# Earlier weight sums, two GpSimd waits, and low-part products last within a tile

## The chip, the cores and the metric

The kernel runs on one core of one Trainium2 chip. The metric is the device time of the whole program in microseconds (us); lower is better. TensorE multiplies matrices, VectorE (DVE), ScalarE (ACT) and GpSimd (POOL) work on elements, and SyncE (SP) issues most DMAs. Each engine runs its own instruction list strictly in order, and the engines wait for one another on semaphores.

## The reference

Four layers run one after the other on `x` of shape (64, 16, 8, 1024). Each layer normalises over groups, multiplies with a 1024 x 1024 matrix, gates, cuts small values to zero and adds the result to `x`:

```python
def _L0_conv_ref(coeffs, W, b, threshold):
    gate = jax.nn.sigmoid(jnp.einsum('bcnd,ed->bcne', coeffs, W) + b)
    gated = coeffs * gate
    return jnp.where(jnp.abs(gated) < threshold, jnp.float32(0.0), gated)

def _gn(v, G=32, eps=1e-5):
    g = v.reshape(B_, H_, W_, G, C_ // G)
    m = jnp.mean(g, axis=(1, 2, 4), keepdims=True)
    s = jnp.var(g, axis=(1, 2, 4), keepdims=True)
    return ((g - m) / jnp.sqrt(s + eps)).reshape(v.shape)

x = x + _L0_conv_ref(_gn(x), L0_conv_W, L0_conv_b, L0_conv_threshold)   # layer 0; layers 1 to 3 alike
```

## The kernel before

**Tiling.** A layer has 16 blocks of 512 rows, and two blocks together are a step: 8 steps a layer, 32 in all, numbered 0 to 31. The normalised rows of a step and the weights are each cut into 2 x 2 quarters, so that a step is a product of 2 x 2 block matrices. Steps 1 to 31 form it from 7 products (phases 0 to 6: A11_B11, A12_B21, S2_T2, S1_T1, S3_T3, S4_B22, A22_T4), some of them of sums and differences of quarters. Step 0 uses 8 plain products (`FIRST_PHASES`, i = 0 to 7), since the combined weights are not there yet. Each product has 4 tiles (e = 0 to 3), one PSUM bank each.

**Precision.** Every f32 operand is split into an f16 high part and an f16 low part. ScalarE writes a high part (`n_hi` L671 and L677, `w_hi` or `split_hi` L722). The low part is the difference: for rows `n_lo` on VectorE (L882, L876) or GpSimd (L1033, L1039), for weights `w_lo` or `split_lo` on VectorE (L918). A tile is 12 matmuls of 128 x 128 by 128 x 512: for each of 4 k-slices high x high, high weight x low row, low weight x high row (L530 and L556). Before the first tile of a product (e = 0) TensorE waits for the row low part of pair 0 ahead of matmul 0, and for that of pair 1 ahead of matmul 6, since a pair is two k-slices.

**The order by hand.** A step has 14 slots, two a phase. Each engine has its own loop over slots, and tables at the top of the file say which slot issues what: `HIGH_SLOT` and `LOW_SLOT` for row splits, `T_SLOT` for the row combinations t1 to t4 on GpSimd (L1049 to L1071), `POST_SLOT` for the chain behind a finished product (sigmoid on ScalarE L636, gating on VectorE L819, magnitude on ScalarE L644, keeping on VectorE L826, adding to `x` by a GpSimd DMA L1027). In slot 6 GpSimd issues low part (S3_T3, 0) and then t4; in slot 7 low part (S3_T3, 1), then the next step's t1, then coefficients of the normalisation (L1010 to L1018, which wait for VectorE's L848); in slot 8 the second t1; in slot 9 low part (S4_B22, 1).

**Next layer's weights.** The four rows of weight quarters (e = 0 to 3) of each of layers 1 to 3 are prepared while the layer before runs, one in every two steps: 12 preparations. A preparation loads two pieces into `landed` (L458), ScalarE sums their magnitudes (`sum_piece`, L702, dumping into `split_hi` and `split_lo`), TensorE spreads the sums over partitions (`spread_sums`, L542, waiting for them), VectorE makes a scale (L890 to L904), and four parts follow: ScalarE high (L722), VectorE low (L918), SyncE stores, with GpSimd combining pieces in between (`combine`, orders 0 to 3: L1081, L1085, L1088, L1092). Slots of `PREP` count from the start of an even step, so slot 15 is slot 1 and slot 19 slot 5 of the odd step behind it: there VectorE has the low parts 1 and 2, and slot 15 is where GpSimd has combine order 2. The first preparation (layer 1, e = 0) has its own table, `FIRST_PREP`, in steps 0 and 1: load in slot 1, sums in slots 6 and 7, scale in slot 8. Its spread stands ahead of product i = 5 of step 0 (L572 to L574), behind a wait for the kept values of C21, and product i = 6 waits for VectorE's maximum of it (L576, `w_max`, L890).

Of the kernel before, what the change touches and what calls it, by code (L numbers as in the profile page):

```python
# [6 lines left out]
P = 128  # L7
# [28 lines left out]
QUARTER = 4  # L36
# [59 lines left out]
LOW_WEIGHT_SLOT = [8, SLOTS + 1, SLOTS + 5, SLOTS + 8]  # L96
STORE_WEIGHT_SLOT = [9, SLOTS + 2, SLOTS + 6, SLOTS + 9]
LOAD_WEIGHT_SLOT = -5
FIRST_PREP = {"load": [1], "sum": [6, 7], "scale": [8], "combine": [13, 14, 15, 18], "high": [12, 14, 17, 21],
              "low": [13, 15, 19, 22], "store": [14, 16, 20, 23]}  # L100
PREP = {"load": [LOAD_WEIGHT_SLOT], "sum": SUM_WEIGHT_SLOT, "scale": [SCALE_WEIGHT_SLOT], "combine": COMBINE_SLOT,
        "high": HIGH_WEIGHT_SLOT, "low": LOW_WEIGHT_SLOT, "store": STORE_WEIGHT_SLOT}
# [13 lines left out]
def build(nc, x_dram, w_dram, b_dram, thr_dram, w_split, out_dram):  # L116
# [6 lines left out]
    with ExitStack() as ctx:  # L123
# [392 lines left out]

        @block.tensor
        def _(pe):
            def tile(step, phase, e):
                layer = step // layer_steps  # L520
                quarter = (PHASES * step + phase) % N_RING
                for k in range(QUARTER):
                    if e == 0 and k % 2 == 0:
                        wait_low(pe, step, phase, k // 2)
                    if step == 1 and k == 0 and phase in (S2_T2, S1_T1, S3_T3, S4_B22):
                        pe.wait_ge(w_lo_ready, weights_done(0, e, {S2_T2: 2, S4_B22: 2, S3_T3: 3, S1_T1: 4}[phase]))
                    if e == 0 and k == 0 and step % layer_steps == 0 and layer > 0:
                        pe.wait_ge(w_reloaded[0][phase], 16 * layer)
                        pe.wait_ge(w_reloaded[1][phase], 16 * layer)
                    for w, n in ((w_hi, n_hi), (w_hi, n_lo), (w_lo, n_hi)):  # L530
                        last = nc.tensor.matmul(  # L531
                            banks[:, bank(step, phase, e // 2).start + e % 2, :],
                            w[:, phase, e, k * P:(k + 1) * P], n[:, quarter, k, :],
                            start=(k == 0 and w is w_hi and n is n_hi), stop=(k == QUARTER - 1 and w is w_lo))
                last.then_inc(products, 1)

            def spread_sums(layer, e):
# [9 lines left out]
            def first_tile(i, e):  # L547

                phase, quarter = FIRST_PHASES[i]
                bank_of = (1 - i // 2 % 2) * QUARTER + e  # L550
                for k in range(QUARTER):
                    if e == 0 and k % 2 == 0:
                        wait_first_low(pe, quarter, k // 2)
                    if i < 4 and k == 0:
                        pe.wait_ge(w_lo_ready, weights_done(0, e, i // 2))
                    for w, n in ((w_hi, n_hi), (w_hi, n_lo), (w_lo, n_hi)):  # L556
                        last = nc.tensor.matmul(
                            banks[:, bank_of, :], w[:, phase, e, k * P:(k + 1) * P], n[:, FIRST_RING[quarter], k, :],
                            start=(i % 2 == 0 and k == 0 and w is w_hi and n is n_hi),
                            stop=(i % 2 == 1 and k == QUARTER - 1 and w is w_lo))  # L560
                last.then_inc(products, 1)

            pe.wait_ge(identity_ready, 2)
# [440 lines left out]
        def _(pool):  # L1004
# [68 lines left out]
            def combine(layer, e, order):  # L1073
                n = prep_index(layer, e)
                low, high = landing(layer, e, 0), landing(layer, e, 1)
                a11, a12, a21, a22 = low[:, 0, :], low[:, 1, :], high[:, 0, :], high[:, 1, :]
                if order == 0:
                    if layer == 0:
                        pool.wait_ge(w_lo_ready, weights_done(0, e, 1))
                    pool.wait_ge(w_summed, 2 * n + 2)  # L1080
                    nc.gpsimd.tensor_tensor(a21, a21, a22, ALU.add).then_inc(w_combined, 1)  # L1081
                elif order == 1:
                    pool.wait_ge(w_combined, done_before(layer, e, 1))
                    pool.wait_ge(w_lo_ready, weights_done(layer, e, 0))
                    nc.gpsimd.tensor_tensor(a11, a21, a11, ALU.subtract).then_inc(w_combined, 1)  # L1085
                elif order == 2:
                    pool.wait_ge(w_combined, done_before(layer, e, 2))
                    nc.gpsimd.tensor_tensor(a12, a12, a11, ALU.subtract).then_inc(w_combined, 1)  # L1088
                else:
                    pool.wait_ge(w_combined, done_before(layer, e, 2))  # L1090
                    pool.wait_ge(w_lo_ready, weights_done(layer, e, 1))
                    nc.gpsimd.tensor_tensor(a22, a22, a11, ALU.subtract).then_inc(w_combined, 1)  # L1092
# [18 lines left out]
            for slot in range(-SLOTS, SLOTS * steps + 2):  # L1111
# [3 lines left out]
                        low_part(*split)  # L1115
                for split in first_in_slot(slot, {(B12, 0): 1, (B12, 1): 2, (B22, 0): 4, (B22, 1): 5}):
                    first_low_part(*split)
                for at, t, b in t_of(slot):
                    if t == T1:
                        t1(at, b)  # L1120
                    if t == T2:
                        t2(at, b)
                    if t == T3:
                        t3(at, b)
                    if t == T4:
                        t4(at, b)
# [42 lines left out]
```

## Time and profile before

| | us |
|---|---|
| median of 3 runs | 2423.44 |
| lowest and highest | 2423.09, 2425.31 |
| the profiled execution | 2419.88 |
| its span, first to last instruction | 2418.3 |
| TensorE matmul busy in the span | 2347.5 (97%) |
| VectorE, ScalarE, GpSimd busy | 2030.6, 1975.6, 1855.6 |

The profile is of one execution. A matmul is shown 0.38 us long but the next one starts 0.216 us after it, so an idle time printed in front of a matmul is 0.16 us shorter than what the stall added to the distance of two matmuls.

### The profile page before, as it was taken

What the parts mean: (1) busy time and instruction counts of PE and PEld (TensorE: products, weight loads), DVE (VectorE), ACT (ScalarE), POOL (GpSimd) and SP (SyncE); (2) the same over time, 40 slices, a digit from 0 to 9 for tenths busy, and PEclk for the clock granted to TensorE, in tenths of its full rate; (3) what the DMA queues carried; (4) which work ended last, traced back from release to release, by engine and by line L of the source; (5) the groups of instructions that cost most, each with busy time, mean ns of one, the idle gap of its engine ahead of it and who ended that gap; (6) DMA issues with size and microseconds to landing.
All of it is one profiled execution on the core that took longest, in us unless ns stands there. A gap on an engine that the chain in (4) does not pass through costs nothing. (4 is left out here: it accounts for less than half of the span.)

```text
span 2418.3 us, 32812 instructions
## 1 busy us (share of the span) xinstructions
PE 2347.5 (97%) x10864; PEld 1065.9 (44%) x10864; DVE 2030.6 (84%) x2681; ACT 1975.6 (82%) x3422; POOL 1855.6 (77%) x1401
## 2 busy tenths in 40 slices
PE   6899999999999999999999999999999999999997
PEld 3344444444444444444444444444444444444443
DVE  8798998989889898898988989899897787877764
ACT  6879788788797889888788887988878977877963
POOL 3778778787787877788778787877878777778763
PEclk9999999999999999999999999999999999999998
DMA  5668686678976778766997767878688767667755
GB/s 209 161 168 203 169 213 168 188 205 216 288 192 176 190 192 210 198 179 163 259 270 197 203 157 207 205 178 210 172 246 234 201 157 183 157 153 196 183 113 131
DMA packets 244203, 465.66 MB, mean 193 GB/s; under 512 B 16448, under 2 KB 37952, under 8 KB 244032
## 3 DMA queue, kind: packets, MB, share of 16 engines
q1 hardware_dynamic: 174400, 329.32, 38.6%
q0 software_dynamic: 69632, 134.23, 34.0%
q8 instruction: 86, 1.41, 0.2%
q14 instruction: 85, 0.70, 0.1%
HBM read 307.25 MB, written 156.24 MB: 192 GB/s over the span
## 5 line engine op out<-in xcount | busy, mean ns | idle before, releaser
L531 PE MATMUL banks<-n_hi,w_hi 128*128 128x512 f16 x3472 | 1316.0, 379 | 22.1 <-POOL n_lo L1033 22.1
L531 PE MATMUL banks<-n_lo,w_hi 128*128 128x512 f16 x3472 | 1315.9, 379 | 0.0
L531 PE MATMUL banks<-n_hi,w_lo 128*128 128x512 f16 x3472 | 1315.9, 379 | 0.0
L654 ACT ACTIVATE n<-xs,coef 128x128 f32<-128x128 f32 x2016 | 837.9, 499 | 65.0 <-DVE coef L856 65.0
L636 ACT ACTIVATE banks<-banks,bias,z_scale 128x512 f32<-128x512 f32 x512 | 361.1, 741 | 262.5 <-DVE banks L784 251.6
L531 PEld LDWEIGHTS banks<-n_hi,w_hi 128*128 128x128 f16 x3472 | 339.7, 98 | 435.3 <-POOL n_lo L1033 28.5
L531 PEld LDWEIGHTS banks<-n_hi,w_lo 128*128 128x128 f16 x3472 | 339.7, 98 | 409.7
L531 PEld LDWEIGHTS banks<-n_lo,w_hi 128*128 128x128 f16 x3472 | 339.7, 98 | 407.0
L826 DVE SCALAR_TENSOR_TENSOR gated<-banks,threshold,gated 128x1024 f32<-128x1024 f32 x256 | 328.4, 1283 | 123.1 <-ACT banks L644 120.4
L1027 POOL DMA_DIRECT2D gated<-out_t x192 | 235.7, 1227 | 205.8 <-DVE gated L826 201.8
L837 DVE BATCH_NORM_STATS2 stats<-xs 128x6 f32<-128x256 f32 x1024 | 353.7, 413 | 11.2 <-DMA xs<-x_t 5.9
L819 DVE SCALAR_TENSOR_TENSOR gated<-banks,n 128x1024 f32<-128x1024 f32 x256 | 307.8, 1203 | 27.9 <-ACT banks L636 17.4
L644 ACT ACTIVATE banks<-gated 128x1024 f32<-128x1024 f32 x256 | 260.8, 1019 | 84.4 <-DVE gated L819 84.4
L1033 POOL TENSOR_TENSOR n_lo<-t_b,n_hi 128x1024 f16<-128x1024 f32 x124 | 286.9, 2314 | 33.9 <-ACT n_hi L671 33.9
L1033 POOL TENSOR_TENSOR n_lo<-n,n_hi 128x1024 f16<-128x1024 f32 x93 | 235.7, 2535 | 0.0
L1033 POOL TENSOR_TENSOR n_lo<-t_a,n_hi 128x1024 f16<-128x1024 f32 x93 | 227.8, 2450 | 0.0
L918 DVE SCALAR_TENSOR_TENSOR split_lo<-landed,w_scale,split_hi 128x1024 f16<-128x1024 f32 (+1 forms) x48 | 216.0, 4500 | 1.7 <-ACT w_hi L722 1.7
L671 ACT ACTIVATE n_hi<-n 128x1024 f16<-128x1024 f32 x186 | 195.5, 1052 | 2.7 <-PE banks L531 2.7
L784 DVE TENSOR_TENSOR banks<-u_sum,banks 128x1024 f32<-128x1024 f32 x124 | 151.2, 1219 | 52.5 <-PE banks L531 52.5
L784 DVE TENSOR_TENSOR u_sum<-u_sum,banks 128x1024 f32<-128x1024 f32 x124 | 150.3, 1212 | 40.4 <-PE banks L531 40.4
L1010 POOL TENSOR_TENSOR group_stats<-group_stats,eps 128x1 f32<-128x1 f32 x128 | 41.5, 325 | 183.3 <-DVE group_stats L848 182.9
L1059 POOL TENSOR_TENSOR t_b<-n,t_a 128x1024 f32<-128x1024 f32 x62 | 149.3, 2408 | 23.2 <-ACT n L654 23.1
(96 smaller groups left out, 2108.8 us busy)
## 6 DMA issues: line engine op xcount, KB each, us to landing
out_t<-gated SPq DMA_DIRECT2D x256, 512.0 KB, 6.1
xs<-out_t SPq DMA_DIRECT2D x192, 512.0 KB, 6.1
gated<-out_t POOLq DMA_DIRECT2D x192, 512.0 KB, 7.1
xs<-x_t SPq DMA_DIRECT2D x64, 512.0 KB, 6.0
gated<-x_t POOLq DMA_DIRECT2D x64, 512.0 KB, 7.4
landed<-w_t SPq DMA_DIRECT2D x24, 512.0 KB, 4.6
w_split<-split_hi SPq DMA_DIRECT2D x84, 128.0 KB, 4.8
w_split<-split_lo SPq DMA_DIRECT2D x84, 128.0 KB, 2.1
```

The source lines that it names most:

```text
L531: last = nc.tensor.matmul(banks[:, bank(step, phase, e // 2).start + e % 2, :], w[:, phase, e, k * P:(k + 1) * P], n[:, quarter, k, :], st ...
L636: last = nc.scalar.activation(z, z, ACT.Sigmoid, bias=bias[:, layer, QUARTER * half + e:QUARTER * half + e + 1], scale=z_scale[:, layer, e ...
L644: nc.scalar.activation(z_of(step, post), gated[:, n % GATED_RING, :, :], ACT.Abs).then_inc(magnitudes, 1)
L654: last = nc.scalar.activation(of_sample(to, s), of_sample(src, s), ACT.Identity, scale=coef[:, b % 2, 0, col:col + 1], bias=coef[:, b % 2, ...
L671: nc.scalar.activation(n_hi[:, q % N_RING, 2 * pair:2 * pair + 2, :], src, ACT.Copy).then_inc(hi_ready, 1)
L784: nc.vector.tensor_tensor(product if to is None else to[:, rows, :], saved[:, rows, :], product, ALU.add).then_inc(ready, 1)
L819: nc.vector.scalar_tensor_tensor(out=gated[:, n % GATED_RING, :, :], in0=z_of(step, post), scalar=1.0 / X_SCALE, in1=normed(post_quarter(p ...
L826: nc.vector.scalar_tensor_tensor(out=gated[:, n % GATED_RING, :, :], in0=z_of(step, post), scalar=threshold[:, layer:layer + 1], in1=gated ...
L837: last = nc.vector.bn_stats(stats[:, :, col:col + 2].rearrange("p v s -> p s v"), half)
L918: nc.vector.scalar_tensor_tensor(out=lo, in0=src, scalar=w_scale[:, n % (2 * QUARTER):n % (2 * QUARTER) + 1], in1=hi, op0=ALU.mult, op1=AL ...
L1027: nc.gpsimd.dma_start(gated[:, r, :, :], src[blk + c, chunk:chunk + 2].rearrange("a p n -> p a n"), accum_op=ALU.add).then_inc(summed[r], 16)
L1033: nc.gpsimd.tensor_tensor(n_lo[:, q, rows, :], low_source(step, phase, pair), n_hi[:, q, rows, :], ALU.subtract).then_inc(lo_pool, 1)
```

## The change

Four edits. `FIRST_PREP` loads the two pieces of layer 1's first weights ahead of SyncE's first slot and has ScalarE sum them in slots 1 and 2. Inside every tile TensorE does three passes over the four k-slices: high x high, low weight x high row, high weight x low row; it waits for row high parts ahead of the first pass and for row low parts ahead of matmuls 8 and 10, and the waits for weights are split in the same way. GpSimd waits in `combine` order 2 for VectorE's low part 1 (layers 1 to 3). And in the slot behind VectorE's low part 2, after its own row low parts, GpSimd waits for that part.

```diff
--- before.py
+++ after.py
@@ -96,7 +96,7 @@
 LOW_WEIGHT_SLOT = [8, SLOTS + 1, SLOTS + 5, SLOTS + 8]
 STORE_WEIGHT_SLOT = [9, SLOTS + 2, SLOTS + 6, SLOTS + 9]
 LOAD_WEIGHT_SLOT = -5
-FIRST_PREP = {"load": [1], "sum": [6, 7], "scale": [8], "combine": [13, 14, 15, 18], "high": [12, 14, 17, 21],
+FIRST_PREP = {"load": [-SLOTS], "sum": [1, 2], "scale": [8], "combine": [13, 14, 15, 18], "high": [12, 14, 17, 21],
               "low": [13, 15, 19, 22], "store": [14, 16, 20, 23]}
 PREP = {"load": [LOAD_WEIGHT_SLOT], "sum": SUM_WEIGHT_SLOT, "scale": [SCALE_WEIGHT_SLOT], "combine": COMBINE_SLOT,
         "high": HIGH_WEIGHT_SLOT, "low": LOW_WEIGHT_SLOT, "store": STORE_WEIGHT_SLOT}
@@ -516,22 +516,26 @@
 
         @block.tensor
         def _(pe):
+            passes = [(w, n, k) for w, n in ((w_hi, n_hi), (w_lo, n_hi), (w_hi, n_lo)) for k in range(QUARTER)]
+
             def tile(step, phase, e):
                 layer = step // layer_steps
                 quarter = (PHASES * step + phase) % N_RING
-                for k in range(QUARTER):
-                    if e == 0 and k % 2 == 0:
-                        wait_low(pe, step, phase, k // 2)
-                    if step == 1 and k == 0 and phase in (S2_T2, S1_T1, S3_T3, S4_B22):
+
+                for w, n, k in passes:
+                    if e == 0 and k % 2 == 0 and w is w_hi:
+                        if n is n_hi:
+                            pe.wait_ge(hi_ready, split_pair(step, phase, k // 2))
+                        else:
+                            wait_low(pe, step, phase, k // 2)
+                    if step == 1 and k == 0 and w is w_hi and n is n_hi and phase in (S2_T2, S1_T1, S3_T3, S4_B22):
                         pe.wait_ge(w_lo_ready, weights_done(0, e, {S2_T2: 2, S4_B22: 2, S3_T3: 3, S1_T1: 4}[phase]))
-                    if e == 0 and k == 0 and step % layer_steps == 0 and layer > 0:
-                        pe.wait_ge(w_reloaded[0][phase], 16 * layer)
-                        pe.wait_ge(w_reloaded[1][phase], 16 * layer)
-                    for w, n in ((w_hi, n_hi), (w_hi, n_lo), (w_lo, n_hi)):
-                        last = nc.tensor.matmul(
-                            banks[:, bank(step, phase, e // 2).start + e % 2, :],
-                            w[:, phase, e, k * P:(k + 1) * P], n[:, quarter, k, :],
-                            start=(k == 0 and w is w_hi and n is n_hi), stop=(k == QUARTER - 1 and w is w_lo))
+                    if e == 0 and k == 0 and n is n_hi and step % layer_steps == 0 and layer > 0:
+                        pe.wait_ge(w_reloaded[0 if w is w_hi else 1][phase], 16 * layer)
+                    last = nc.tensor.matmul(
+                        banks[:, bank(step, phase, e // 2).start + e % 2, :],
+                        w[:, phase, e, k * P:(k + 1) * P], n[:, quarter, k, :],
+                        start=(k == 0 and w is w_hi and n is n_hi), stop=(k == QUARTER - 1 and n is n_lo))
                 last.then_inc(products, 1)
 
             def spread_sums(layer, e):
@@ -548,16 +552,18 @@
 
                 phase, quarter = FIRST_PHASES[i]
                 bank_of = (1 - i // 2 % 2) * QUARTER + e
-                for k in range(QUARTER):
-                    if e == 0 and k % 2 == 0:
-                        wait_first_low(pe, quarter, k // 2)
-                    if i < 4 and k == 0:
-                        pe.wait_ge(w_lo_ready, weights_done(0, e, i // 2))
-                    for w, n in ((w_hi, n_hi), (w_hi, n_lo), (w_lo, n_hi)):
-                        last = nc.tensor.matmul(
-                            banks[:, bank_of, :], w[:, phase, e, k * P:(k + 1) * P], n[:, FIRST_RING[quarter], k, :],
-                            start=(i % 2 == 0 and k == 0 and w is w_hi and n is n_hi),
-                            stop=(i % 2 == 1 and k == QUARTER - 1 and w is w_lo))
+                for w, n, k in passes:
+                    if e == 0 and k % 2 == 0 and w is w_hi:
+                        if n is n_hi:
+                            pe.wait_ge(hi_ready, first_split_pair(quarter, k // 2))
+                        else:
+                            wait_first_low(pe, quarter, k // 2)
+                    if i < 4 and k == 0 and n is n_hi:
+                        pe.wait_ge(w_hi_ready if w is w_hi else w_lo_ready, weights_done(0, e, i // 2))
+                    last = nc.tensor.matmul(
+                        banks[:, bank_of, :], w[:, phase, e, k * P:(k + 1) * P], n[:, FIRST_RING[quarter], k, :],
+                        start=(i % 2 == 0 and k == 0 and w is w_hi and n is n_hi),
+                        stop=(i % 2 == 1 and k == QUARTER - 1 and n is n_lo))
                 last.then_inc(products, 1)
 
             pe.wait_ge(identity_ready, 2)
@@ -1084,6 +1090,9 @@
                     pool.wait_ge(w_lo_ready, weights_done(layer, e, 0))
                     nc.gpsimd.tensor_tensor(a11, a21, a11, ALU.subtract).then_inc(w_combined, 1)
                 elif order == 2:
+                    if layer > 0:
+
+                        pool.wait_ge(w_lo_ready, weights_done(layer, e, 1))
                     pool.wait_ge(w_combined, done_before(layer, e, 2))
                     nc.gpsimd.tensor_tensor(a12, a12, a11, ALU.subtract).then_inc(w_combined, 1)
                 else:
@@ -1115,6 +1124,10 @@
                         low_part(*split)
                 for split in first_in_slot(slot, {(B12, 0): 1, (B12, 1): 2, (B22, 0): 4, (B22, 1): 5}):
                     first_low_part(*split)
+                for layer, e, part in preps_of(slot - 1, "low"):
+                    if part == 2:
+
+                        pool.wait_ge(w_lo_ready, weights_done(layer, e, part))
                 for at, t, b in t_of(slot):
                     if t == T1:
                         t1(at, b)
```

## Rows read from the trace of the kernel before

**Rows 1.** Windows: stretch, its length, TensorE busy, matmuls, granted clock, DMA.
```profile
83.40:93.60 10.20, 2.95 (x9) 0.50 0.90 193
176.00:186.00 10.00, 6.87 (x32) 1.00 0.52 176
2300.00:2400.00 100.00, 100.00 (x465) 1.00 0.52 111
```

**Rows 2.** Waits of TensorE: whole span, then 200 to 1802 us alone (total, times, longest).
```profile
PE banks L531 <- POOL n_lo L1033: 22.1, 13, 3.1
...
PE banks L531 <- POOL n_lo L1033: 18.6, 11, 2.3
```

**Rows 3.** Timeline of TensorE: start, length, what, idle before and who ended it.
```profile
90.65 1.20 PE L542 MATMUL banks<-identity,w_sum 128*128 128x128 f32 x4 [10.96 <-ACT split_lo L702]
...
180.64 0.39 PE L531 MATMUL banks<-n_hi,w_hi 128*128 128x512 f16 x1 [3.13 <-POOL n_lo L1033]
...
622.86 0.39 PE L531 MATMUL banks<-n_hi,w_hi 128*128 128x512 f16 x1 [1.93 <-POOL n_lo L1033]
```

**Rows 4.** Timeline of VectorE in step 7.
```profile
577.40 4.75 DVE L918 SCALAR_TENSOR_TENSOR split_lo<-landed,w_scale,split_hi 128x1024 f16<-128x1024 f32 x1
...
600.12 10.58 DVE L918 SCALAR_TENSOR_TENSOR split_lo<-landed,w_scale,split_hi 128x1024 f16<-128x1024 f32 x1
```

**Rows 5.** Timeline of GpSimd in step 7.
```profile
577.25 1.72 POOL L1088 TENSOR_TENSOR landed<-landed 128x512 f32<-128x512 f32 x1
...
600.33 2.58 POOL L1033 TENSOR_TENSOR n_lo<-t_a,n_hi 128x1024 f16<-128x1024 f32 x1
...
604.75 2.56 POOL L1033 TENSOR_TENSOR n_lo<-t_a,n_hi 128x1024 f16<-128x1024 f32 x1
606.84 2.76 POOL L1049 TENSOR_TENSOR t_a<-n 128x1024 f32<-128x1024 f32 x1
615.49 0.19 POOL L1010 TENSOR_TENSOR group_stats<-group_stats,eps 128x1 f32<-128x1 f32 x1 [5.88 <-DVE group_stats L848]
...
620.69 2.12 POOL L1033 TENSOR_TENSOR n_lo<-n,n_hi 128x1024 f16<-128x1024 f32 x1
```

**Rows 6.** Groups by form: line, form, count | busy us, mean ns of one | idle before.
```profile
L918 DVE SCALAR_TENSOR_TENSOR split_lo<-landed,w_scale,split_hi 128x1024 f16<-128x1024 f32 x36 | 207.0, 5751 | 1.7 <-ACT w_hi L722 1.7
...
L918 DVE SCALAR_TENSOR_TENSOR w_lo<-u_sum,w_scale,w_hi 128x1024 f16<-128x1024 f32 x3 | 3.8, 1275 | 0.0
```

**Rows 7.** Timeline of ScalarE in step 0.
```profile
58.55 1.03 ACT L644 ACTIVATE banks<-gated 128x1024 f32<-128x1024 f32 x1 [4.49 <-DVE gated L819]
...
63.49 1.03 ACT L644 ACTIVATE banks<-gated 128x1024 f32<-128x1024 f32 x1 [2.58 <-DVE gated L819]
...
89.37 1.04 ACT L702 ACTIVATE split_lo<-landed 128x1024 f16<-128x1024 f32 x1
...
98.07 1.42 ACT L636 ACTIVATE banks<-banks,bias,z_scale 128x512 f32<-128x512 f32 x2 [3.20 <-PE banks L557]
...
118.73 1.42 ACT L636 ACTIVATE banks<-banks,bias,z_scale 128x512 f32<-128x512 f32 x2 [3.23 <-PE banks L557]
```

**Rows 8.** DMA issues: what, queue, count, KB each, median us from issue to landing.
```profile
landed<-w_t SPq DMA_DIRECT2D x24, 512.0 KB, 4.6
```

**Rows 9.** Timeline of VectorE in step 0.
```profile
78.23 1.28 DVE L826 SCALAR_TENSOR_TENSOR gated<-banks,threshold,gated 128x1024 f32<-128x1024 f32 x1 [2.75 <-ACT banks L644]
...
86.34 1.28 DVE L826 SCALAR_TENSOR_TENSOR gated<-banks,threshold,gated 128x1024 f32<-128x1024 f32 x1 [2.02 <-ACT banks L644]
...
93.31 0.36 DVE L890 TENSOR_REDUCE w_max<-banks 128x1 f32<-128x256 f32 x1
...
108.38 1.28 DVE L826 SCALAR_TENSOR_TENSOR gated<-banks,threshold,gated 128x1024 f32<-128x1024 f32 x1 [2.51 <-ACT banks L644]
...
122.37 2.22 DVE L918 SCALAR_TENSOR_TENSOR split_lo<-landed,w_scale,split_hi 128x1024 f16<-128x1024 f32 x1 [1.70 <-ACT w_hi L722]
```

**Rows 10.** Timeline of GpSimd at the start of step 1.
```profile
130.85 1.27 POOL L1085 TENSOR_TENSOR landed<-landed 128x512 f32<-128x512 f32 x1 [1.17 <-DVE w_lo L918]
132.09 2.12 POOL L1033 TENSOR_TENSOR n_lo<-n,n_hi 128x1024 f16<-128x1024 f32 x1
```

## What the change should do to the time

> **What bounds the kernel now.** I read the windows first. In a late stretch TensorE is busy all the time and works on 465 matmuls in 100 us [rows 1]; the first two only reach into the window, so there is one per 0.216 us at full clock; a tile of 12 then takes 2.59 us and a product of 48 matmuls 10.36 us. The kernel has 32 x 12 matmuls in step 0 and 31 x 28 x 12 behind it, 10,800 in all, about 2330 us at that distance, of a span of 2418.3 us. So TensorE is the bound, and only an edit that closes a hole in TensorE's list can gain. Next I read the waits. Three kinds of hole are left besides start and tail. One lies at 79.69 to 90.65 us: the spread of layer 1's first sums waits 10.96 us for ScalarE's second sum [rows 3]. Then 13 waits for a row low part on GpSimd, 22.1 us together; 11 of them, 18.6 us, lie between 200 and 1802 us [rows 2], one in each odd step from 3 to 23. One of 3.13 us is the like of them in step 1 [rows 3], which leaves 22.1 - 18.6 - 3.1 = 0.4 us for the last. A printed idle is 0.16 us short of the loss, so the eleven cost 18.6 + 11 x 0.163 = 20.4 us, that in step 1 3.3 us, the small one 0.5 us.
>
> The timelines of step 7 show why the eleven exist. TensorE stops ahead of matmul 6 of product S4_B22 (pair 1) at 622.86 us [rows 3], released by GpSimd's low part of 620.69 [rows 5]. That stood behind coefficients at 615.49, for which GpSimd had idled 5.88 us, waiting for VectorE [rows 5]. VectorE was late because its low part 2 of the weights, begun at 600.12, took 10.58 us [rows 4]; the same operation takes 1.28 us where GpSimd is quiet [rows 6]. All that time GpSimd ran four operations back to back, the first from 600.33, the last ending at 606.84 + 2.76 = 609.60 [rows 5]; VectorE ended 1.10 us after that, at 610.70. Part 1 has the same habit: 4.75 us instead of 1.28 [rows 4].
>
> **The wait behind low part 2.** GpSimd still runs its low part of 600.33 to 602.91, then stands. If VectorE ends 1.1 us after GpSimd goes quiet, it ends at 604.0, 6.7 us earlier than now. Queued behind the waiting instruction are t4, low part (S3_T3, 1) and t1. Without the stretching they take some 2.4, 2.1 and 2.4 us (the uncrowded low part has 2.12 [rows 5]), so low part (S3_T3, 1) ends at about 608.5 instead of 604.75 + 2.56 = 607.3 [rows 5]. Who waits for that: product S3_T3. Its start is two steps back from the stall: matmul 6 was due at 622.86 - 1.93 - 0.16 = 620.77, so S4_B22 began at 619.47 and S3_T3 at 609.11. It needed pair 1 ahead of matmul 6, at 610.4; with the new order ahead of matmul 10, at 611.3. Slack 2.8 us, so the wait costs nothing; without that cover it would cost its 1.2 us, 12 times. On the other side the coefficients, the second t1 and low part (S4_B22, 1) move forward with VectorE: after t1 at 610.9, coefficients 1.4, t1 2.4, low part 2.1, done by 617 where matmul 10 needs it at 621.6. The eleven holes close, 20.4 us, and step 1's of 3.3 us too.
>
> **The wait in combine order 2.** GpSimd came to L1088 at 577.25, VectorE to part 1 at 577.40 [rows 4, 5]. No trace shows this wait. From below it is a gain: L1088 itself shrinks by the 0.45 us by which it was stretched (1.72 against 1.27 for L1085 [rows 10]). From above it is the whole 4.75 us of part 1 [rows 4]. I take VectorE's quiet 1.28 us, since GpSimd then stands; L1088 begins at about 578.7 and what is behind it (low part (S2_T2, 0), coefficients, low part (S2_T2, 1)) loses about 1 us, while the coefficients' own input comes 3.5 us sooner. Cost nothing.
>
> **The passes.** TensorE issues the same 12 weight loads and matmuls per tile, so their distance stays; its two added waits per product are for high parts, finished before the low parts that it waits for today. The low part of pair 0 is wanted 8 x 0.216 = 1.7 us later, of pair 1 4 x 0.216 = 0.86 us later. Alone, this shortens every stall at pair 1 by up to 0.86 us. At the start the first tile may begin on high parts, a microsecond or so earlier; this is lost again at product 5, which waits for VectorE's kept C21, 78.23 + 1.28 = 79.51 us [rows 9], while TensorE already is there at 79.5 today.
>
> **The sums.** ScalarE idles 4.49 us until 58.55 and 2.58 us until 63.49, both times waiting for VectorE's gating [rows 7]; these gaps follow its work of slots 1 and 2, and two sums of 1.04 us each [rows 7] fit in. The two loads pass the loads of step 1's rows in SyncE's list, which wait for ring slots anyway; a load lands 4.6 us after its issue [rows 8], some 25 us before slot 1. So the spread comes on time: product 5 starts at about 79.5 + 1.0 (the four spread matmuls take 1.20 us [rows 3], overlapping) = 80.6 us, 11 us earlier. What is late next? Product 6 would be due at 80.6 + 10.36 = 90.9 us, but waits for VectorE's maximum, ready at 93.31 + 0.36 = 93.67 [rows 9]. VectorE works from 86.34 up to there without idling, and at 86.34 it had waited for ScalarE, which no longer has the sum ahead of its magnitude and comes 0.94 us sooner. So 92.7: a stall of 1.8 us. A stall of 3.13 us left the clock full [rows 1, 3], where the 10.96 us halved it for 10.24 us [rows 1]; of the nine matmuls in that window five are of product 5, and their 5 x 0.216 = 1.1 us too much goes as well.
>
> Further down I follow the other engines. ScalarE leaves slot 8 some 2 us sooner, and its 3.20 us wait for TensorE at 98.07 [rows 7] is gone; then the handing to and fro with VectorE carries 4.5 us to VectorE's kept C22 at 108.38 [rows 9]. VectorE works without a pause until 120.7, now 116.2. The 3.23 us wait at 118.73 [rows 7] goes as well, so the 1.70 us wait at 122.37 [rows 9] does: part 0 of the weights starts at 116.3, about 6 us earlier. GpSimd's L1085 at 130.85 hangs on VectorE's next weights, so it is at 125.0, and the row low part behind it ends at 132.09 + 2.12 - 5.9 = 128.3 [rows 10]. That is pair 1 of step 1's product A12_B21. TensorE: product 6 at 92.8, step 1 at 113.5, A12_B21 at 123.9, its matmul 10 due at 126.0; it waits to 128.3. Today that matmul starts at 136.2 (back from 180.64: 180.64 - 3.3 - 6 x 0.216 - 4 x 10.36 - 0.5 = 134.1, plus 10 x 0.216). Gain 7.9 us, then 0.5 and 3.3 us for the two stalls further on in step 1.
>
> **The sum.** 7.9 + 0.5 + 3.3 + 20.4 = 32.1 us of the span of 2418.3 us: 2386.2. The profiled execution took 2419.9 us, 1.6 us around its span; the median of the runs shown is 2423.4, 3.6 us above it. I take the gain from the median: 2391.3 us.
>
> **A rule weighed against this.** The rows show VectorE's 10.58 us outlasting four GpSimd operations, ending 1.10 us after the last [rows 4, 5]. The Trainium skill (SBUF — State Buffer, "SBUF: two separate sides") says that the second port pair is an exclusive lock which a GpSimd operation, or a VectorE one with two SBUF inputs, holds "for the whole instruction". By that rule VectorE would lose one GpSimd operation, end near 604.2 already today, and most of the 10.58 us would be its own; the trace does not agree as far as one instruction goes. If the rest is its own, the sum would be that of the third rival, 2437 us.
>
> **The rivals.** (1) The step-0 gain goes elsewhere: the engines behind product 5 don't move, the low part stays at 134.2, and step 1 gains only 136.2 - 134.2 = 2.0 instead of 7.9 us: 2397. For it: VectorE is at work nearly throughout; against it: the three waits of ScalarE and VectorE that vanish. 14%. (2) Standing GpSimd does not free VectorE any sooner overall, and only the order acts: 12 x 0.86 + 0.5 + 7.9 = 18.7 us, 2404.7. Against it: 1.28 us in quiet [rows 6]. 6%. (3) Slower: low part 2 takes its 10.58 us whatever GpSimd does. GpSimd then stands from 602.9 to 610.7, low part (S3_T3, 1) ends at 615.2, and S3_T3, which needs it at 611.3, stalls 3.9 us where S4_B22 stalled 2.1; 12 x 1.8 = 22 us lost against 7.9 + 0.5 gained in steps 0 and 1: 2437. It decides from the point where VectorE's part 2 lasts over 6.7 us (604.0 + 2.8 - 600.1). 4%. (4) The sums do not come earlier, for the loads or for ScalarE's order: 20.4 + 3.3 us, 2399.7. Against it: both gaps. 3%.
>
> **How the numbers follow.** The forecast has 73%; its own range is 2386 to 2396 (the step-0 chain by two or three us either way, the spread of the runs). With rivals 1, 2 and 4 the range is 2384 to 2405, which leaves out rival 3 and a tail. Runs of this kernel tell 0.2%, about 5 us, from no change. Faster 0.94, same 0.02, slower 0.04.
>
> **What would show it.** Right: low parts 1 and 2 at 1.3 to 4 us; no wait of TensorE for GpSimd in odd steps; no wait on the sum at product 5, one of about 2 us on the maximum, one near 128 us. Wrong: part 2 still near 10 us, TensorE waiting at S3_T3, or a matmul distance over 0.216 us.

## The result

The changed kernel takes 2388.65 us against 2423.27 us before, medians of four runs each (2388.53 to 2391.30, and 2422.21 to 2425.31): a ratio of 0.9858, 95% interval 0.9845 to 0.9871. That is 34.6 us faster, where 32.1 were forecast.

The page of the changed kernel, its head and the chain that ended last:

```profile
span 2387.0 us, 32807 instructions
...
PE 2347.9 (98%) x10864; PEld 1067.4 (45%) x10864; DVE 1963.4 (82%) x2681; ACT 1975.5 (83%) x3422; POOL 1858.4 (78%) x1401
...
PE 94%; DVE 3%; POOL 1%; issue 1%; ACT 0%; DMA 0%; POOLq 0%; SPq 0%; ACTq 0%; DVEq 0%
```

TensorE does the same work in a span 31.3 us shorter, and the chain back from the end runs through TensorE for 94% of the span: hardly any hole is left after the start. VectorE's busy time fell by 67 us although it does the same work, so what fell is time in which its instructions were held up. Its long low parts of the weights fell by more, from 207.0 [rows 6] to 84.9 us. Some 47 us came back elsewhere, where TensorE waits for nothing: its row low parts and the short last low parts of the weights take longer (changed kernel, then the kernel before):

```profile
L924 DVE SCALAR_TENSOR_TENSOR split_lo<-landed,w_scale,split_hi 128x1024 f16<-128x1024 f32 x36 | 84.9, 2359 | 0.0
L888 DVE TENSOR_TENSOR n_lo<-n,n_hi 128x1024 f16<-128x1024 f32 x93 | 171.3, 1842 | 0.0
L924 DVE SCALAR_TENSOR_TENSOR split_lo<-landed,w_scale,split_hi 128x512 f16<-128x512 f32 x12 | 29.4, 2454 | 0.0
```

```profile
L882 DVE TENSOR_TENSOR n_lo<-n,n_hi 128x1024 f16<-128x1024 f32 x93 | 144.7, 1556 | 0.0
L918 DVE SCALAR_TENSOR_TENSOR split_lo<-landed,w_scale,split_hi 128x512 f16<-128x512 f32 x12 | 8.9, 746 | 0.0
```

All waits of TensorE in the changed kernel (what waited, for whom, total, times, longest):

```profile
PE banks L546 <- ACT w_lo L708: 11.6, 3, 8.8
PE banks L563 <- ACT n_hi L683: 4.0, 1, 4.0
PE banks L563 <- issue: 3.0, 1, 3.0
PE banks L563 <- DVE w_lo L924: 3.0, 1, 3.0
PE banks L535 <- POOL n_lo L1039: 0.4, 1, 0.4
```

Of the 13 waits for a row low part of [rows 2] one is left, 0.4 us in step 1. The 11 us wait for the sum of [rows 3] is gone; in its place stands a wait of 3.0 us ahead of product 6. The profile names no releaser for that one; the kernel waits there for VectorE's maximum, which ends 0.10 us sooner, at 93.68 us (its row stands further down). The spread, which stood at 90.65, and the two waits in TensorE's timeline, then the windows that answer to [rows 1]:

```profile
79.82 0.61 PE L546 MATMUL banks<-identity,w_sum 128*128 128x128 f32 x4
...
93.78 0.38 PE L563 MATMUL banks<-n_hi,w_hi 128*128 128x512 f16 x1 [3.00 <-issue]
...
129.23 0.39 PE L535 MATMUL banks<-n_lo,w_hi 128*128 128x512 f16 x1 [0.36 <-POOL n_lo L1039]
```

```profile
95.10:98.50 3.40, 3.40 (x10) 0.50 0.25 58
176.00:186.00 10.00, 10.00 (x48) 1.00 0.90 206
2300.00:2360.00 60.00, 60.00 (x279) 1.00 0.45 99
```

The matmul distance is what it was (279 in 60 us, 465 in 100 us before). After the 3.0 us wait the granted clock is at 0.50 (1.2 of 2.4 GHz) from 95.1 to 98.5 us. Step 7 again, VectorE and then GpSimd, answering to [rows 4, 5]:

```profile
562.93 1.27 DVE L924 SCALAR_TENSOR_TENSOR split_lo<-landed,w_scale,split_hi 128x1024 f16<-128x1024 f32 x1
...
583.47 3.89 DVE L924 SCALAR_TENSOR_TENSOR split_lo<-landed,w_scale,split_hi 128x1024 f16<-128x1024 f32 x1
```

```profile
564.29 1.27 POOL L1097 TENSOR_TENSOR landed<-landed 128x512 f32<-128x512 f32 x1 [1.09 <-DVE split_lo L924]
...
583.68 2.59 POOL L1039 TENSOR_TENSOR n_lo<-t_a,n_hi 128x1024 f16<-128x1024 f32 x1
587.44 2.37 POOL L1077 TENSOR_TENSOR t_b<-n,t_b 128x1024 f32<-128x1024 f32 x1 [1.17 <-DVE split_lo L924]
589.76 2.15 POOL L1039 TENSOR_TENSOR n_lo<-t_a,n_hi 128x1024 f16<-128x1024 f32 x1
```

Both waits are there, 1.1 and 1.2 us of idle GpSimd, and both low parts of the weights are short: 1.27 us instead of 4.75, 3.89 instead of 10.58. Part 2 ends 1.09 us after GpSimd's low part of 583.68 does, the lag that the prediction read off the kernel before.

Where the 31.3 us of the span came from: step 1's matmul 10 of A12_B21 stands at 129.23 instead of 136.2 us, 7.0; the two stalls further on in step 1, 0.5 and 3.3; the eleven of steps 3 to 23, 20.4. Together 31.2. The median moved 3.3 us more than the profiled pair, because the profiled execution of before was 3.4 us below its own median and that of after at its own. The granted clock of the runs fits this: of the 27 runs of the kernel before that were timed beside the experiments, the 8 with a mean clock of 0.994 or 0.995 took 2420.0 to 2422.0 us and the 10 with 0.992 or less 2423.7 to 2427.5; the profiled one has 0.994, and the four of the changed kernel have 0.995 to 0.997. Where in the slower executions the clock was low, no trace shows.

### The profile page after: what moved, and what is told of

Same layout as the page of the kernel before. It is cut to its first block, busy times and chain, and to the rows that moved or that the text cites. A ratio compares the mean times of both kernels' runs of the same rounds, so it can differ in the third digit from the quotient of the medians.

```text
span 2387.0 us, 32807 instructions
## 1 busy us (share of the span) xinstructions
PE 2347.9 (98%) x10864; PEld 1067.4 (45%) x10864; DVE 1963.4 (82%) x2681; ACT 1975.5 (83%) x3422; POOL 1858.4 (78%) x1401
## 4 chain that ended last, share of the span: by engine, by line
PE 94%; DVE 3%; POOL 1%; issue 1%; ACT 0%; DMA 0%; POOLq 0%; SPq 0%; ACTq 0%; DVEq 0%
PE banks L535 94%; DVE w_lo L924 1%; DVE stats L843 1%; DVE n L874 0%; DMA xs<-x_t 0%; PE banks L546 0%; DVE gated L825 0%; ACT banks L650 0%; DVE gated L832 0%; POOL gated L1033 0%; DVE n_lo L882 0%; DVE n_lo L888 0%; POOL n_lo L1045 0%; POOL coef_turned L1020 0%; DVE group_stats L854 0%
## 5 line engine op out<-in xcount | busy, mean ns | idle before, releaser
L535 PE MATMUL banks<-n_lo,w_hi 128*128 128x512 f16 x3472 | 891.3, 379 | 0.4 <-POOL n_lo L1039 0.4
L535 PE MATMUL banks<-n_hi,w_hi 128*128 128x512 f16 x3472 | 891.1, 379 | 0.0
L535 PE MATMUL banks<-n_hi,w_lo 128*128 128x512 f16 x3472 | 890.8, 379 | 0.0
L1039 POOL TENSOR_TENSOR n_lo<-t_b,n_hi 128x1024 f16<-128x1024 f32 x124 | 281.6, 2271 | 66.0 <-ACT n_hi L677 66.0
L1039 POOL TENSOR_TENSOR n_lo<-n,n_hi 128x1024 f16<-128x1024 f32 x93 | 249.6, 2684 | 0.0
L1039 POOL TENSOR_TENSOR n_lo<-t_a,n_hi 128x1024 f16<-128x1024 f32 x93 | 221.4, 2380 | 0.0
L790 DVE TENSOR_TENSOR v_sum<-u_sum,banks 128x1024 f32<-128x1024 f32 x62 | 75.6, 1220 | 125.5 <-PE banks L535 125.5
L888 DVE TENSOR_TENSOR n_lo<-n,n_hi 128x1024 f16<-128x1024 f32 x93 | 171.3, 1842 | 0.0
L1077 POOL TENSOR_TENSOR t_b<-n,t_b 128x1024 f32<-128x1024 f32 x62 | 160.2, 2584 | 14.0 <-DVE split_lo L924 14.0
```

The lines of the kernel that those rows point to most:

```text
L535: last = nc.tensor.matmul(banks[:, bank(step, phase, e // 2).start + e % 2, :], w[:, phase, e, k * P:(k + 1) * P], n[:, quarter, k, :], st ...
L790: nc.vector.tensor_tensor(product if to is None else to[:, rows, :], saved[:, rows, :], product, ALU.add).then_inc(ready, 1)
L888: nc.vector.tensor_tensor(n_lo[:, q, rows, :], low_source(step, phase, pair), n_hi[:, q, rows, :], ALU.subtract).then_inc(lo_dve, 1)
L1039: nc.gpsimd.tensor_tensor(n_lo[:, q, rows, :], low_source(step, phase, pair), n_hi[:, q, rows, :], ALU.subtract).then_inc(lo_pool, 1)
```

## The experiments

Each kernel was timed beside the kernel before on the same chip. Medians, ratio to the kernel before with its 95% interval, and what was left in it or taken out:

| kernel | us | before | ratio |
|---|---|---|---|
| sums alone | 2419.96 | 2422.92 | 0.9983 (0.9974 to 0.9993) |
| passes alone | 2411.75 | 2422.92 | 0.9950 (0.9935 to 0.9965) |
| wait behind part 2 alone | 2396.64 | 2422.92 | 0.9884 (0.9870 to 0.9899) |
| wait in order 2 alone | 2396.68 | 2422.92 | 0.9885 (0.9871 to 0.9900) |
| changed, old passes | 2389.43 | 2424.14 | 0.9861 (0.9847 to 0.9876) |
| changed, old sums | 2395.90 | 2424.55 | 0.9885 (0.9871 to 0.9900) |
| changed, no order 2 wait | 2389.79 | 2424.55 | 0.9860 (0.9845 to 0.9875) |
| changed, no part 2 wait | 2390.67 | 2424.55 | 0.9862 (0.9846 to 0.9879) |
| changed, neither wait | 2407.84 | 2424.55 | 0.9935 (0.9920 to 0.9949) |
| changed, wait ahead of the low part | 2389.61 | 2424.14 | 0.9861 (0.9846 to 0.9876) |
| changed, scale in slot 7 | 2391.53 | 2424.14 | 0.9870 (0.9853 to 0.9886) |
| the same, order 1 in slot 15 | 2392.11 | 2424.14 | 0.9871 (0.9856 to 0.9886) |

The intervals are some 3.5 us to either side for most, so the 1 to 3 us that part the last kernels of the table from one another and from the changed one are not resolved by the times; what is said of them below is read off the traces.

**The wait behind low part 2, alone in the kernel before.**

```diff
                 for split in first_in_slot(slot, {(B12, 0): 1, ...}):
                     first_low_part(*split)
+                for layer, e, part in preps_of(slot - 1, "low"):
+                    if part == 2:
+                        pool.wait_ge(w_lo_ready, weights_done(layer, e, part))
```

> The kernel before with GpSimd's wait behind VectorE's low part 2 alone. Theory (part 2 held up by GpSimd's back-to-back list is the whole cause of the twelve stalls): part 2 takes 3.6 us, the stalls at S4_B22 go, 20.4 + 3.3 us, 2399 to 2400; the hole of 11 us stays. Rival, the length of part 2 is its own: it stays at 10.3 us, GpSimd stands, S3_T3 stalls about 3.9 us in each odd step, 2445. Rival, parts 1 and 2 make the backlog together: about two thirds of the gain, 2407.

It takes 2396.64 us, 26.3 less. The theory holds: the medians beat it by some 3 us, and the profiled spans differ by less than it says, 2418.3 - 2396.2 = 22.1 us. The rival in which part 2 has its length of its own is out, and so is that of two thirds of the gain. The hole of 11 us stays, of the waits for a row low part one is left, and part 2 is 10.3 us no longer (TensorE's waits, then VectorE's low parts 0 to 2 as a group: count | busy, mean ns of one):

```profile
PE banks L542 <- ACT split_lo L702: 11.2, 1, 11.2
...
PE banks L531 <- POOL n_lo L1033: 0.4, 1, 0.4
...
L918 DVE SCALAR_TENSOR_TENSOR split_lo<-landed,w_scale,split_hi 128x1024 f16<-128x1024 f32 x36 | 128.8, 3579 | 1.7 <-ACT w_hi L722 1.7
```

**The wait in combine order 2, alone in the kernel before.**

```diff
                 elif order == 2:
+                    if layer > 0:
+                        pool.wait_ge(w_lo_ready, weights_done(layer, e, 1))
                     pool.wait_ge(w_combined, done_before(layer, e, 2))
```

> The kernel before with GpSimd's wait for VectorE's low part 1 in combine order 2 alone. Theory: part 1 falls from 4.75 to 1.27 us, but VectorE's 3.5 us come back as idle time before slot 19, part 2 still takes 10.3 us, and the twelve stalls stay: within 1 us of the kernel before. Rival, the backlog adds up over both parts: the stalls shrink by up to 2 us each, 2400 to 2407.

The theory fell: 2396.68 us, the same 26 us as the other wait, and of the twelve stalls only the one of step 1 is left. Its trace shows why. In step 7, VectorE's part 1 and part 2; TensorE's first matmul of S1_T1; GpSimd's last operation under part 2 and the row low part that TensorE used to wait for; then TensorE's waits:

```profile
571.18 1.27 DVE L918 SCALAR_TENSOR_TENSOR split_lo<-landed,w_scale,split_hi 128x1024 f16<-128x1024 f32 x1
...
591.75 10.59 DVE L918 SCALAR_TENSOR_TENSOR split_lo<-landed,w_scale,split_hi 128x1024 f16<-128x1024 f32 x1
```

```profile
592.53 0.38 PE L531 MATMUL banks<-n_hi,w_hi 128*128 128x512 f16 x1
```

```profile
598.48 2.77 POOL L1049 TENSOR_TENSOR t_a<-n 128x1024 f32<-128x1024 f32 x1
...
612.34 2.13 POOL L1033 TENSOR_TENSOR n_lo<-n,n_hi 128x1024 f16<-128x1024 f32 x1
```

```profile
PE banks L542 <- ACT split_lo L702: 11.8, 1, 11.8
...
PE banks L531 <- POOL n_lo L1033: 0.9, 1, 0.9
```

Part 2 still takes 10.59 us. But S1_T1 begins at 592.53 here, so part 2 starts 0.78 us ahead of it; in the kernel before it started 600.12 - 598.75 = 1.37 us behind (S1_T1 began one product ahead of the 609.11 that the prediction worked out for S3_T3). The 3.5 us that part 1 no longer loses are not swallowed by idle time on the way to slot 19, as I had expected; 2.1 us of them arrive there. The row low part ends at 614.47, and matmul 6 needs it at 613.25 + 6 x 0.216 = 614.54. So the stalls needed both held-up parts, and either wait is enough to close them. This one does it narrowly: the low part ends 0.07 us ahead of matmul 6 in step 7 and some 0.35 us in most others, and in steps 9 and 21 matmul 6 still stands 0.16 and 0.05 us late.

**Each wait taken out of the changed kernel, and both.**

```diff
-                    if layer > 0:
-                        pool.wait_ge(w_lo_ready, weights_done(layer, e, 1))
```

> The changed kernel without GpSimd's wait in combine order 2; the wait behind low part 2 stays. Theory: the eleven stalls of steps 3 to 23 stay closed, since each wait alone closed them; part 1 takes 4.75 us again, which costs a stall of 1 to 2 us in step 1 only: 2390. Rival, the two waits add up, 2400.

2389.79 us, as the theory has it; the waits for a row low part are two, 1.9 us in all, both in step 1.

```diff
-                for layer, e, part in preps_of(slot - 1, "low"):
-                    if part == 2:
-                        pool.wait_ge(w_lo_ready, weights_done(layer, e, part))
```

> The changed kernel without GpSimd's wait behind low part 2; the wait in combine order 2 stays. Theory: low part 2 takes 10.3 us again but begins 2 us sooner, so the eleven stalls of steps 3 to 23 stay closed, with 0.34 + 0.86 us to spare; step 1, where TensorE is 7 us earlier and the other engines are not, gets a stall of 2 us at S4_B22 back: 2391 to 2393. Rival, the two waits add up, 2400.

2390.67 us, a little under the theory's 2391 to 2393; again two waits, 3.9 us in all, both in step 1. With both taken out:

> The changed kernel without both GpSimd waits. Theory: low parts 1 and 2 take 4.75 and 10.3 us again, the twelve stalls are back, shortened by the 0.86 us of the order, and step 1 gives part of the sums' gain back in two stalls: 2405 to 2406. Rival, the parts add up as they did alone (3.0 and 11.2 us): 2408.9.

2407.84 us: 19 us slower than the changed kernel, where the medians without one of them are 1 and 2 us slower. It lies between theory and rival, so what the order and the sums are worth together without the waits is not pinned to the microsecond. The stalls are back, 14 of them:

```profile
PE banks L535 <- POOL n_lo L1039: 15.9, 14, 3.1
```

**The order of the matmuls, alone and taken out.** The edit is that of the change, in `tile` and `first_tile`.

> The kernel before with the new order of the matmuls alone. Theory: each of the 12 stalls at S4_B22 is shortened by the 0.86 us between matmul 6 and matmul 10 and no more, the small one in step 1 goes, the hole of 11 us stays: 12 x 0.86 + 0.5 = 10.8 us, 2412.5, and low part 2 of the weights still takes 10.3 us. Rival, the stalls give back nothing because the chain behind them is bound by VectorE and GpSimd and not by TensorE: 2423. Rival, the order closes the stalls alone: 2400.

2411.75 us, 11.2 less by the medians, where 10.8 were expected. The profile shows less:

```profile
PE banks L535 <- POOL n_lo L1039: 13.8, 12, 2.8
```

The waits for row low parts fell by 8.3 us from the 22.1 of [rows 2], and the profiled spans differ by 5.1. Of the eleven stalls ten are 0.78 to 0.86 us shorter, as the theory has it, but that of step 9 is 0.58 us longer (1.83 against 1.25), that of step 1 only 0.31 shorter, and the profiled run is the slowest of the four. So the match with the median is in part luck.

> The changed kernel with the old order of the matmuls. Theory: with the twelve stalls gone the order is worth only what it is worth at step 1's A12_B21, where the low part ends near 129.2 and matmul 6 now needs it instead of matmul 10: 0.9 us slower than the changed kernel, 2389.5. Rival, the order is worth its 10.8 us here too: 2399.

2389.43 us: with the stalls closed the order is worth some 0.8 us, as the theory has it, which the times do not tell from nothing. The profiled execution has the wait at step 1's A12_B21 ahead of matmul 6, 2.9 us. The same edit that gains 11 us alone is nearly idle beside the waits, since it shortens stalls that no longer exist.

**The earlier sums, alone and taken out.**

```diff
-FIRST_PREP = {"load": [1], "sum": [6, 7], "scale": [8], ...
+FIRST_PREP = {"load": [-SLOTS], "sum": [1, 2], "scale": [8], ...
```

> The kernel before with the earlier load and sums alone. Theory (a string of walls: product 5 of step 0 waits for the sum, product 6 for VectorE's maximum, step 1's A12_B21 for a row low part on GpSimd): the low part ends near 129.2 as in the changed kernel, so TensorE's matmul 6 there starts near 129.2 instead of 135.4; some 5 to 6 us are gained, 2417 to 2418, and the eleven later stalls stay as they are, 20.4 us in sum. Rival, the whole hole of 11 us is gained: 2412. Rival, nothing behind product 5 moves and it is all given back: 2421 to 2423.

2419.96 us, 3.0 less, the median of ten runs; less than the 5 to 6 expected. The profiled execution, whose span of 2419.0 us is no shorter than that of the kernel before, shows how it is given back, in TensorE's timeline and windows:

```profile
129.10 0.39 PE L531 MATMUL banks<-n_hi,w_hi 128*128 128x512 f16 x1 [1.06 <-POOL n_lo L1033]
141.10 0.39 PE L531 MATMUL banks<-n_hi,w_hi 128*128 128x512 f16 x1 [1.46 <-POOL n_lo L1033]
175.48 0.39 PE L531 MATMUL banks<-n_hi,w_hi 128*128 128x512 f16 x1 [3.12 <-POOL n_lo L1033]
619.51 0.39 PE L531 MATMUL banks<-n_hi,w_hi 128*128 128x512 f16 x1 [1.97 <-POOL n_lo L1033]
...
620.10:623.50 3.40, 3.40 (x10) 0.50 1.02 413
```

Its third row is the stall of 180.64 [rows 3], 5.2 us sooner: of the hole of 11 us, half is left there, as the walls behind it hold. The rest goes in three stretches of 3.4 us at half clock, each costing about 1.7 us: behind the stall of 175.48, that of 619.51 and the one at 1653.29. The profiled execution of before has none behind its stalls.

> The changed kernel with the load and the sums of the first next-layer weights back in their old slots. Theory: the hole of 11 us at product 5 is back, step 1's A12_B21 reaches matmul 10 near 136.2 instead of 129.2, and with the later stalls closed by the waits all 7.0 us of that stay: 2395.7. Rival, the sums are worth what they were worth alone, 3 us: 2391.7.

2395.90 us: beside the waits the sums are worth some 7 us, as the traces give it.

**The wait put ahead of GpSimd's own low part.** The same three lines are gone from behind the low parts.

```diff
+                for layer, e, part in preps_of(slot - 1, "low"):
+                    if part == 2:
+                        pool.wait_ge(w_lo_ready, weights_done(layer, e, part))
                 for split in splits_of(slot, LOW_SLOT):
                     if split[1:] in LOW_ON_POOL:
                         low_part(*split)
```

> The changed kernel with GpSimd's wait for VectorE's low part 2 put ahead of GpSimd's own low part of that slot instead of behind it. Theory (VectorE ends 1.1 us after GpSimd goes quiet): part 2 now meets no GpSimd operation and takes 1.3 to 2 us instead of 3.6; GpSimd's low part (S3_T3, 0) comes about 1 us later, has slack, and the time stays within 1 us of the changed kernel. Rival, part 2 has a slow part of its own: it stays at 3 us or more.

Part 2 in step 7:

```profile
583.42 1.27 DVE L924 SCALAR_TENSOR_TENSOR split_lo<-landed,w_scale,split_hi 128x1024 f16<-128x1024 f32 x1
```

GpSimd's low part now follows at 584.78. With none of GpSimd's element operations beside it the instruction takes the 1.27 us of the uncrowded form [rows 6]; so of the 10.58 us no more than that was its own. The time, 2389.61 us, is that of the changed kernel: what is saved off TensorE's path is worth nothing here.

**Two walls behind one another in step 0.**

```diff
-FIRST_PREP = {"load": [-SLOTS], "sum": [1, 2], "scale": [8], ...
+FIRST_PREP = {"load": [-SLOTS], "sum": [1, 2], "scale": [7], ...
```

> The changed kernel with VectorE's scale of the first next-layer weights in slot 7 instead of 8, ahead of two low parts of weights. Theory (the walls stand one behind the other): the maximum is ready near 87, TensorE no longer waits 3.0 us ahead of product 6 and keeps its clock there, but meets the low part at step 1's A12_B21 that ends near 129.2 as before, so that wait grows from 0.4 to about 5 us and the time stays within 1 us of the changed kernel. Rival, wait and half clock at product 6 are a loss of their own: 5 us faster, 2383.7.

The wait ahead of product 6 is gone, and the next wall takes its place and a little more (TensorE):

```profile
114.39 0.39 PE L535 MATMUL banks<-n_lo,w_hi 128*128 128x512 f16 x1 [0.66 <-POOL n_lo L1039]
129.00 0.39 PE L535 MATMUL banks<-n_lo,w_hi 128*128 128x512 f16 x1 [4.08 <-POOL n_lo L1039]
```

2391.53 us, some 3 us slower than the changed kernel by the medians, with intervals that overlap: the theory's "within 1 us" is not met by them (the profiled runs are 0.6 us apart), and the rival of a gain of 5 us is out. One thing the theory left out is in the trace: the half clock moved along with the wait.

```profile
129.40:132.70 3.30, 3.30 (x9) 0.50 1.06 338
```

In the changed kernel such a stretch lies at 95.1 to 98.5 us, ahead of the second wall, which swallows it; behind that wall nothing does. TensorE passes the wall 0.2 us sooner and ends its last matmul 1.5 us later. Then the second wall was moved as well:

```diff
-FIRST_PREP = {..., "scale": [7], "combine": [13, 14, 15, 18], ...
+FIRST_PREP = {..., "scale": [7], "combine": [13, 15, 15, 18], ...
```

> As the one before, and GpSimd's combine order 1 of the first next-layer weights in slot 15 instead of 14, behind row low part (A12_B21, 1) instead of ahead of it. Theory: that low part then ends near 126.6 instead of 129.2, the second wall comes 2 to 2.6 us sooner, and so does all that follows: 2386 to 2387. Rival, the two low parts of weights that VectorE has then meet GpSimd at work, the kept values of C12 come 2 us later and step 1 stalls there: 2388 to 2390.

```profile
126.46 0.39 PE L535 MATMUL banks<-n_lo,w_hi 128*128 128x512 f16 x1 [1.52 <-POOL n_lo L1039]
131.19 0.39 PE L535 MATMUL banks<-n_hi,w_hi 128*128 128x512 f16 x1 [1.54 <-DVE gated L832]
142.11 0.39 PE L535 MATMUL banks<-n_lo,w_hi 128*128 128x512 f16 x1 [2.97 <-POOL n_lo L1039]
```

The low part ends 2.5 us sooner, as the theory has it, and C12's kept values and the next low part are late instead, as the rival has it: 2392.11 us. From product 5 to the middle of step 1 TensorE waits for one or another of the three other engines, and in these two runs the shift of one wall uncovered the next. None of these kernels beats the changed one.

## Why the prediction was right

**Direction, size and place held.** The span was put at 2386.2 and is 2387.0. Of the four terms three came out whole, since the stalls that they price are gone: the eleven of 20.4 us, step 1's 0.5 and 3.3. The first, 7.9, measured 7.0. The median was put at 2391.3 and is 2388.65: the gain was worked out from the holes of one execution of the kernel before and taken from its median, and the 3.4 us between the two, which the sum does not explain, went as well. Those 3.4 us of the 34.6 were not forecast; only the 31.3 us of the spans speak for the sum.

**The term that was off** is the chain through steps 0 and 1, and in it two steps. The maximum was to be ready 0.94 us sooner, at 92.7, for VectorE "works from 86.34 up to there without idling". VectorE did start sooner, but its two low parts of weights in between took as much longer (VectorE, kernel before, then changed kernel):

```profile
87.54 3.53 DVE L918 SCALAR_TENSOR_TENSOR w_lo<-t_b,w_scale,w_hi 128x1024 f16<-128x1024 f32 x2
```

```profile
85.39 1.28 DVE L832 SCALAR_TENSOR_TENSOR gated<-banks,threshold,gated 128x1024 f32<-128x1024 f32 x1 [1.09 <-ACT banks L650]
86.59 4.48 DVE L924 SCALAR_TENSOR_TENSOR w_lo<-t_b,w_scale,w_hi 128x1024 f16<-128x1024 f32 x2
...
93.32 0.36 DVE L896 TENSOR_REDUCE w_max<-banks 128x1 f32<-128x256 f32 x1
```

They end at 91.07 in both kernels, not so long after they begin; GpSimd's combines run up to 89.3 in both (87.60 + 1.72 and 87.61 + 1.72). So the maximum stands at 93.32 against 93.31 before [rows 9]. The wait ahead of product 6 is then 3.0 us and not 1.8. I had seen just this mechanism in step 7 and did not apply it here: a busy engine was taken for an engine at work. The forecast is near in spite of this step. And that wait did cost clock, against the forecast: the granted clock is 0.50 from 95.1 to 98.5. Both errors stay nearly without effect, because the second wall decides: the row low part of A12_B21 ended at 129.17 instead of the 128.3 forecast (134.21 before [rows 10]), and this 0.9 us is the whole miss of the span.

**The waits.** Low part 2 was to end at 604.0 in the old timeline, 3.9 us after its start: it takes 3.5 to 3.9. Low part 1 was to take 1.28 and takes 1.27. The slack of what is queued behind the waits held. But the step that gave the whole of the stalls to part 2 was too narrow: the run with the order 2 wait alone shows that part 1's 3.5 us were as necessary, and that I wrote "Cost nothing" for an edit that by itself gains 26 us. The gain that was seen in it, the 0.45 us by which L1088 shrinks, is not one: it is shown shorter, but the operation behind it begins 1.24 us after it (564.29 to 565.53) where it began 1.23 us after it before (577.25 to 578.48). In the sum this did no harm, as the two causes close the same stalls and were counted once.

**The order** was taken as 0.86 us a stall, if alone; the trace shows that in ten stalls of twelve. **The start**: the first product begins at 17.9 instead of 19.2 us, and the gain is gone at product 5, as forecast, but not by waiting there: the spread of 79.82 has no idle time ahead of it. TensorE's clock was at half from 30.2 to 37.0 us, 6.8 us instead of 3.4 in the kernel before; the 3.4 us more cost about 1.7 us, and the start was 1.3 us ahead. In the run with the wait ahead of the low part TensorE does wait there, 0.8 us.

**The rule weighed.** The Trainium skill (SBUF — State Buffer, "SBUF: two separate sides") describes a second port pair that one of VectorE and GpSimd holds for a whole instruction. That the two exclude each other agrees with the 1.27 us of part 2 where the wait stands ahead of GpSimd's low part. That the loser waits for one instruction only, as the prediction read the rule, does not agree with part 2: in the run with the order 2 wait alone it outlasts GpSimd's back-to-back operations and ends 1.09 us after the last (591.75 + 10.59 against 598.48 + 2.77). Part 0 of the same preparations does lose one operation only, as the last section shows.

## What to carry to other kernels

A long instruction on a busy engine is not always work: compare it with the same form elsewhere in the trace, and if it ends a fixed time after another engine goes quiet, give that engine a short wait at that place. Before adding up edits ask which stall each one closes; here the parts gain 26, 26, 11 and 3 us alone and 35 together, because three of them act on the same twelve stalls. And when a hole is closed, walk on to the next wait with the new times, since it usually decides what is left of the gain.

## What the runs showed of the hardware

VectorE's low part of weights, with both inputs in SBUF, can lose far more than one GpSimd operation: beside four of GpSimd's operations back to back, part 2 took 10.3 to 10.6 us in all 12 preparations of the kernel before; behind one operation it takes 3.5 to 3.9 us, behind none 1.27 us. GpSimd lost no time by it: its operations began 2.10, 2.32 and 2.09 us apart beside the long part 2 of step 7 (600.33, 602.43, 604.75, 606.84) and 2.09, 2.32 and 2.10 us apart without it, in the run with the wait ahead of the low part.

It is not so everywhere. Part 0 in the kernel before begins in the middle of a GpSimd operation, loses that one alone and gets in ahead of the next, which then is the one held up, 3.11 us instead of 2.12 (step 7, VectorE and then GpSimd):

```profile
540.17 2.28 DVE L918 SCALAR_TENSOR_TENSOR split_lo<-landed,w_scale,split_hi 128x1024 f16<-128x1024 f32 x1
```

```profile
539.13 2.24 POOL L1081 TENSOR_TENSOR landed<-landed 128x512 f32<-128x512 f32 x1
541.34 3.11 POOL L1033 TENSOR_TENSOR n_lo<-n,n_hi 128x1024 f16<-128x1024 f32 x1
```

Part 2, which loses all four, begins 0.2 us ahead of the first of them (600.12 against 600.33). Why the one gets in and the other does not was not shown.

The clock after a stall is not a matter of the stall's length alone. A stall of 1.97 us at 619.51 in the run with the sums alone was followed by half clock, and one of 3.13 us in the kernel before was not [rows 1, 3]. In the profiled executions 3 of the 14 stalls on a row low part came with it in the kernel with the sums alone, 1 of 12 in that with the order alone and none of 13 in the kernel before. Kernels with many stalls are also the uneven ones: the sums alone ranged from 2415.1 us, at a mean granted clock of 0.996, to 2422.5 us at 0.992. That such stretches make up the 3.4 us between the median and the profiled execution of the kernel before fits the clocks of its runs, but no trace of a slower run shows them.
